# First-layer projections reordered, with the first unit's row maxima issued between the last tiles' projections

### What is the reference?

```python
mod = (_silu(L0_c) @ L0_wmod).reshape(2, 6, 1, -1)
sa, ca, ga, sb, cb, gb = (mod[:, 0], ..., mod[:, 5])
ga = (2 * (ga >= 0) - 1) * jnp.maximum(jnp.abs(ga), 0.25)
gb = (2 * (gb >= 0) - 1) * jnp.maximum(jnp.abs(gb), 0.25)
h = _layernorm(x, axis=-1) * (1 + ca) + sa
x = x + ga * attention0(h, w_qkv, w_out)        # softmax(causal(q k^T / 4)) v, then @ w_out
h = _layernorm(x, axis=-1) * (1 + cb) + sb
x = x + gb * ffn0(h, ...)                       # silu(gate) * up, quantized weights
...                                             # layer 1: the same with rope, grouped keys, ternary weights
```

### Which lines change?

Layer 0 projects the pieces of its first two tiles in the order u = 0, 2, 1, 3 over both tiles, the first unit's pieces first, with four PSUM banks in use for them; these are stored and loaded for unit 0 before the rest is stored. From the second piece of tile 2 on, two maxima tasks (with two banks instead of three) follow each piece and each half of values, 22 of the 40 in all. The other 18 follow the last projection, each with one gate group or two modulation groups. The gates are limited by VectorE and multiplied into the weights by GpSimd in the last unit of layer 0. The columns of the query and key weights are reordered on their way in, so that in device memory the four heads of one feature lie beside each other: query and key loads have wider rows, and keys take three loads a unit instead of six, in both layers. ScalarE evaluates one small Exp ahead of the first unit, in both layers. The ones under the key parts of two slots are written at the start.

```diff
+K_RUNS = [(0, 0, 3), (3, 0, 2), (5, 0, 1)]
+LOADED = (TERMS + len(K_RUNS)) * 16
...
+FIRST_ORDER = ([(0, 0), (0, 2), (0, 1), (0, 3), (1, 0), (1, 2), (1, 1), (1, 3)]
+               + [(n, u) for n in range(2, NTILE) for u in range(4)])
...
+V_AFTER = {(1, 2): 0, (1, 3): 1, (2, 3): 2, (3, 3): 3}
+TURN_AFTER = {(0, 1): 1, (1, 2): 2, (1, 3): 3}
+FIRST_RING = [5, 7]
+def piece_bank(p):
+    return 2 + p % (4 if p < EARLY_PIECES else 3)
...
+def maxima_at(n, step):
+    first = 2 * (6 * (n - EARLY) + step - 1)
+    return range(first, first + 2) if first >= 0 else ()
+OVERLAPPED = 2 * 6 * (NTILE - NTILE // B) - 2
...
# SyncE
-                        if L:
-                            sp.dma_start(ks[DK * t:DK * (t + 1), bass.ds(slot, 1), 0], ...
-                        else:
-                            sp.dma_start(ks[DK * t:DK * (t + 1), bass.ds(slot, 1)], ...
+                    for t, part, n in K_RUNS:
+                        rows = slice(DK * t, DK * (t + n))
+                            sp.dma_start(ks[rows, bass.ds(slot, 1)].rearrange("p o h q -> p (o h q)"),
+                                         kd[L, part:part + n, bass.ds(b, 1), bass.ds(g * GROUP * DK, GROUP * DK)]
+                                         .rearrange("s o (d h) q -> s d (o h q)", h=GROUP)).then_inc(s["ld"], 16)
...
+                if L == 0:
+                    store_parts(0, (0, 2))
+                    store_parts(1, (0, 2))
+                    stored_first((0, 2))
+                    load(0, 0)
+                    store_parts(0, (1, 3))
+                    store_parts(1, (1, 3))
+                    sp.wait_ge(s["ld"], LOADED)
+                    load(1, 1)
+                    stored_first((1, 3))
+                    store_parts(2)
+                    store_parts(3)
...
# TensorE
-                if L == 0:
-                    gates()
-                pe.wait_ge(s["ld"], LOADED)
-                for i in range(NTASK):
-                    use_bank(L, 0, 0, 0, i, i)
-                    if L == 0 and i % 3 == 1 and i // 3 < len(late):
-                        mm = modulation(*late[i // 3], 0)
+                    for p, (n, u) in enumerate(FIRST_ORDER):
+                        project_first(n, u)
+                        first_maxima(n, u)
+                        if (n, u) in V_AFTER:
+                            for j in range(2):
+                                project_v(0, V_AFTER[n, u], (j,))
+                                first_maxima(V_AFTER[n, u], QU[0] + j)
+                        if (n, u) in TURN_AFTER:
+                            turn_in(TURN_AFTER[n, u])
...
+                    for i in range(OVERLAPPED, NTASK):
+                        after = i - OVERLAPPED
+                        use_bank(0, 0, 0, 0, i, i)
+                        if after < len(gates):
+                            gate(*gates[after])
+                        elif after < len(gates) + len(late) // 2:
+                            for g in late[2 * (after - len(gates)):2 * (after - len(gates)) + 2]:
+                                mm = modulation(*g, 0)
...
+                    pe.wait_ge(s["mx_red"], NTASK)
                     pe.wait_ge(gate_out, 2 * B)
-                    pe.wait_ge(mod_ready, 2)
...
# values(), called from unit 0's third step on
+                if k == 0 and L == 0 and isinstance(unit, int) and unit == 0:
+                    pe.wait_ge(mod_ready, 2)
# ScalarE, ahead of exps(L, 0)
+                act.wait_ge(consts, 1)
+                act.activation(rms[:, 0, 0:1], ones[:, :], ACT.Exp)
...
# VectorE
+            key_ones(0)
+            key_ones(1)
...
+                    if L == 0 and last and k == 0:
+                        dve.wait_ge(gate_out, 2 * B)
+                        for i in range(2 * B):
+                            floor_gate(i)
+                    if L == 0 and last and k - 1 in O_MUL_AT:
+                        dve.wait_ge(wo_ready, B * (O_MUL_AT[k - 1] + 1))
...
# GpSimd
-                if L == 0:
-                    floor_gates()
                 attend(L, 0, first=True)
-                if L == 0:
-                    gate_weights()
```

More of the change, by code:

```diff
@@ L44 @@
 KROWS = M_ROW + PARTS
-LOADED = 2 * TERMS * 16
+K_RUNS = [(0, 0, 3), (3, 0, 2), (5, 0, 1)]
+assert [first + i for _, first, n in K_RUNS for i in range(n)] == K_PART
+LOADED = (TERMS + len(K_RUNS)) * 16
 SLOTS = 3
@@ L124, with piece, bank_free, value_bank @@
 TURN_AT = {PV_LAG + 2: 1, KT + PV_LAG + 2: 0}
+FIRST_ORDER = ([(0, 0), (0, 2), (0, 1), (0, 3), (1, 0), (1, 2), (1, 1), (1, 3)]
+               + [(n, u) for n in range(2, NTILE) for u in range(4)])
+def piece(L, n, u):
+    return 3 * n + u if L else FIRST_ORDER.index((n, u))
+EARLY_PIECES = FIRST_ORDER.index((2, 0))
+V_AFTER = {(1, 2): 0, (1, 3): 1, (2, 3): 2, (3, 3): 3}
[3 more added lines that the diff above has]
+    return 2 + p % (4 if p < EARLY_PIECES else 3)
+def bank_free(p):
+    return max([q + 1 for q in range(p) if piece_bank(q) == piece_bank(p)], default=0)
+def value_bank(n, j):
+    return 6 + (j if n < EARLY else 0)
+def value_bank_free(n, j):
+    return max([2 * m + i + 1 for m in range(n + 1) for i in range(2)
+                if (m, i) < (n, j) and value_bank(m, i) == value_bank(n, j)], default=0)
+def maxima_at(n, step):
+    first = 2 * (6 * (n - EARLY) + step - 1)
+    return range(first, first + 2) if first >= 0 else ()
+OVERLAPPED = 2 * 6 * (NTILE - NTILE // B) - 2
 EARLY = NTILE // B
@@ L158, in uses_before, with ring_bank @@
     return NTASK if isinstance(unit, int) and unit == 0 else unit * USES + NTASK - 1
-def ring_bank(before, n):
+def ring_bank(L, before, n):
+    if L == 0 and isinstance(before, int) and before == 0:
+        return FIRST_RING[n % len(FIRST_RING)]
     return 1 + ((before if isinstance(before, int) else NTASK - 1) + n) % BANKS
@@ L391, in _, with store_parts @@
                     sp.dma_start(rope[:, 1, :], rope_sin).then_inc(rope_in, 16)
-                def store_parts(n):
+                def store_parts(n, pieces=range(QU[L])):
                     b, half, rows = n // QH, n % QH, GROUP * DK
-                    for u in range(QU[L]):
-                        sp.wait_ge(s["q_parts"], QU[L] * n + u + 1)
+                    for u in pieces:
+                        sp.wait_ge(s["q_parts"], piece(L, n, u) + 1)
                         if u < 2:
@@ L434, in rows_out, with stored_first @@
                                          mpart[:, half, part, :]).then_inc(s[f"mr{half}"], 16)
[L436 to L446, removed]
+                def stored_first(pieces):
+                    for n in range(2):
+                        for u in pieces:
+                            sp.wait_ge(s["q_out"][n][u], OUT[u])
+                if L == 0:
[10 more added lines that the diff above has]
+                    store_parts(3)
+                else:
+                    store_parts(0)
+                    store_parts(1)
+                    stored_first(range(QU[L]))
+                    load(0, 0)
+                    store_parts(2)
+                    store_parts(3)
+                    sp.wait_ge(s["ld"], LOADED)
+                    load(1, 1)
                 rows_out(0, 0)
@@ L506, in _, with gate @@
             pe.wait_ge(consts, 1)
[L508 to L516, removed]
+            def gate(L, b, i):
+                for k in range(CH):
+                    mm = pe.matmul(ps[:, GATE_BANK[2 * L + b], i * D:(i + 1) * D], csb[:, L, k, b, :],
+                                   modulation_weights(L, (GA, GB)[i], k), start=(k == 0), stop=(k == CH - 1))
+                if i:
+                    mm.then_inc(gate_mm, 1)
             def group_sums(i):
@@ L552, in project, with project_first @@
                 project_v(L, n)
+            def project_first(n, u):
+                s, p = S[0], piece(0, n, u)
+                pe.wait_ge(s["p_hT"], CH * (n + 1))
+                if bank_free(p):
+                    pe.wait_ge(s["q_rest"], bank_free(p))
+                for k in range(CH):
+                    mm = pe.matmul(ps[:, piece_bank(p), :], w0[:, k, P * u:P * (u + 1)], hT[:, n % 2, k, :],
+                                   start=(k == 0), stop=(k == CH - 1))
+                mm.then_inc(s["q_mm"], 1)
             def project_qk(L, n):
@@ L564, in project_qk, with project_v @@
                     mm.then_inc(s["q_mm"], 1)
-            def project_v(L, n):
+            def project_v(L, n, halves=range(2)):
                 s, w = S[L], (w0, w1)[L]
                 v_at, v_n = (2 * D, D) if L == 0 else (D + KV_HEADS * DK, KV_HEADS * DK)
-                for j in range(2):
+                for j in halves:
                     if n == 0 and L:
                         pe.wait_ge(S[0]["d_add"], 2 * (NTILE - 1) + j + 1)
-                    if n >= 1:
+                    if L == 0 and value_bank_free(n, j):
+                        pe.wait_ge(s["v_ev"], value_bank_free(n, j))
+                    if L and n >= 1:
```

(179 more changed lines are left out.)

161 lines of the change are left out of this document (73 added, 88 removed).

### What did one profiled run look like?

How to read it: one execution, slowest core, us unless ns; L and a number is a source line. 1 busy time by engine, 2 the same in 40 slices (tenths; PEclk the granted TensorE clock), 3 DMA queues, 4 the chain that set the end, 5 groups by cost and what they waited for, 6 DMA issues and landing times. The chain is left out here.

```text
span 1001.3 us, 17810 instructions
## 1 busy us (share of the span) xinstructions
PE 886.2 (89%) x5079; PEld 467.0 (47%) x5084; DVE 741.7 (74%) x1807; ACT 481.3 (48%) x706; POOL 326.2 (33%) x476
## 2 busy tenths in 40 slices
PE   5998999999999977879889479999999999588895
PEld 3665433334443453636546223333334334467775
DVE  6739898989986657373458888898988875567664
ACT  2540666666666533122123415666666666265442
POOL 1349142221222105444614511221122223034355
PEclk9995899999999999899999757999999999899998
DMA  8494542355500061000001533101111000000001
GB/s 299 120 205 54 66 55 41 36 64 64 64 0 2 1 226 42 1 0 1 0 1 40 118 79 42 33 18 34 42 40 40 1 1 1 1 0 1 22 22 43
DMA packets 43863, 48.06 MB, mean 48 GB/s; under 512 B 8096, under 2 KB 37920, under 8 KB 43552
## 3 DMA queue, kind: packets, MB, share of 16 engines
q1 hardware_dynamic: 43808, 47.35, 22.6%
HBM read 34.61 MB, written 12.32 MB: 47 GB/s over the span
## 5 line engine op out<-in xcount | busy, mean ns | idle before, releaser
L935 ACT ACTIVATE shared<-ps 128x1024 f32<-128x1024 f32 (+3 forms) x384 | 297.3, 811 | 170.3 <-PE ps L629 167.6
L613 PE MATMUL ps<-ks_a,qs_a 96*128 96x512 bf16 (+3 forms) x768 | 230.6, 353 | 20.7 <-ACT vall_a L921 9.8
L1139 DVE TENSOR_REDUCE mraw<-ps 128x1 f32<-128x512 f32 (+2 forms) x352 | 228.0, 681 | 26.8 <-PE ps L618 17.9
L1463 POOL TENSOR_SCALAR_AFFINE_SELECT shared<-shared 128x256 f32<-128x256 f32 x256 | 102.9, 408 | 393.2 <-ACT shared L935 390.0
L629 PE MATMUL ps<-qs_a,ks_a 99*128 99x512 bf16 (+3 forms) x768 | 181.0, 329 | 4.8 <-DVEq L1078 3.5
L647 PE MATMUL ps<-shared,vbuf 128*32 128x512 f32 (+3 forms) x1536 | 163.2, 498 | 1.4 <-POOL shared L1463 0.5
L613 PEld LDWEIGHTS ps<-ks_a,qs_a 96*128 96x128 bf16 x768 | 71.0, 102 | 192.0 <-DVE mraw L1139 88.6
L1136 DVE CUSTOM_DVE_ANT_0 ps<-ps,causal 128x384 f32<-128x384 f32 (+1 forms) x256 | 152.5, 652 | 5.8 <-PE ps L613 4.2
L712 PE MATMUL ps<-hT,qs_a 128*128 128x512 f32 x192 | 92.5, 632 | 14.6 <-DVE shared L1320 14.4
L629 PEld LDWEIGHTS ps<-qs_a,ks_a 99*128 99x128 bf16 x768 | 64.3, 98 | 71.3 <-ACT shared L935 43.0
L716 PE MATMUL ps<-hp,gu1r 128*128 128x512 f32 x256 | 65.3, 412 | 14.4 <-DVE qs_a L1372 7.3
(11 more groups left out here) (152 smaller groups left out, 1156.0 us busy)
## 6 DMA issues: line engine op xcount, KB each, us to landing
qs_a<-q_parts SPq DMA_DIRECT2D x96, 128.0 KB, 3.8
ks_a<-k_parts SPq DMA_DIRECT2D x48, 128.0 KB, 5.9
q_parts<-shared SPq DMA_DIRECT2D x16, 192.0 KB, 2.8
q_parts<-attn_a SPq DMA_DIRECT2D x16, 192.0 KB, 2.8
xres<-in_x SPq DMA_DIRECT2D x4, 512.0 KB, 8.6
ks_a<-in_guT SPq DMA_DIRECT2D x1, 2048.0 KB, 11.5
out<-xres SPq DMA_DIRECT2D x4, 512.0 KB, 3.0
shared<-in_wmod SPq DMA_DIRECT2D x1, 1536.0 KB, 14.9
```

The lines of the kernel that those rows point to most:

```text
L613: mm = pe.matmul(ps[:, bank, n * j:n * (j + 1)], qs[0:M_ROW, slot, half, h, P * q:P * (q + 1)], ks[0:M_ROW, slot, 0 if L else h, at:at + n ...
L935: act.activation(prob[:, k % RING, 2 * pair:2 * pair + 2, 0:TILE - off], ps[:, 4 + 2 * pair:6 + 2 * pair, 0:TILE - off], ACT.Exp).then_inc ...
L1139: dve.tensor_reduce(mraw[:, int(kind == "tail"), heads[0]:heads[-1] + 1, half * KT + q], ps[:, bank, 0:m * len(heads)].rearrange("p (h k) ...
L1463: pool.affine_select(out=v, in_=v, compare_op=ALU.is_ge, fill=0.0, base=0, pattern=[[0, 2], [1, P]], channel_multiplier=-1).then_inc(s["dg ...
```

### How long did it take before?

| | before |
|---|---|
| median of 3 runs | 1003.5 us (1003.22 to 1004.72) |
| the profiled execution's own time | 1003.02 us |
| its span in the profile | 1001.3 us |
| mean granted TensorE clock | 0.938 of full speed |
| TensorE busy | 886.2 us (89%) |
| VectorE busy | 741.7 us (74%) |
| ScalarE busy | 481.3 us (48%) |
| GpSimd busy | 326.2 us (33%) |

### Faster or slower?

Slower: a run takes 0.74% more time than it did.

| | before | after |
|---|---|---|
| median | 1003.43 us (4 runs) | 1011.3 us (1010.57 to 1013.05, 4 runs) |
| ratio of after to before, 95% interval | | 1.0074 [1.0061, 1.0087] |
| span of the profiled execution | 1001.3 us | 1009.9 us |
| mean granted TensorE clock | 0.938 | 0.937 |
| VectorE busy | 741.7 us | 750.0 us |

What follows compares the result with a forecast made beforehand. Projections were taken as bound by TensorE, the maxima up to the first scores by VectorE. Terms: 10 (earlier first scores) + 2 (early Exp) - 1 (gate limits) = 11 us off, giving 992.5 us, range 987 to 1000 us.

Steps and rivals of the forecast that it cites:

- the wider loads: Query and key loads of the attention units: said to shorten transfers that the units do not wait for; no term in the sum.
- The rival in which TensorE stalls on this load: Before first scores: unit 0's load lands late, TensorE stalls 5 us or more, 1007 us in all; slower had chance 0.05.
- its other steps: After the stall: half clock stretches gates and remaining tasks to the old length; gate limits hold up the last unit 5 us.
- the gate limits: Layer 0's last unit: about 10 us of VectorE where it idles; 1 us charged for output projections waiting for weights.
- first scores: End of the maxima stage in layer 0: expected at 91 to 92 us, 10 us earlier than before.
- The overlap of maxima and projections: Projection stage: 22 tasks fit into VectorE's idle time with 15 us of reductions; projections and overlapped maxima end near 71 us.
- where 7 were forecast: Projection stage: the matmuls of the 22 overlapped tasks add an estimated 7 us to TensorE.
- The 18 remaining tasks: Behind the last projection, with the gates among them: 20 us to the first scores, an estimate.
- The early Exp: Ahead of the first unit in each layer: takes the 1.28 us table load off the path, twice at best.

### Why the prediction of a faster kernel was wrong

The main cause: the change asks for the first attention unit's queries and keys (unit 0's load) at about 44 us, and they land at 60.7. The maxima tasks that need them stand in TensorE's program ahead of the next projections, so it stands for 16.73 us, and from 50 to 60 us no engine computes. The forecast was 992.5 us, measured were 1011.3; of these 18.8 us, this wait is 16.7. It also costs about 2.9 us more: the granted clock is 0.50 when work begins again, and the first maxima and four projections take 5.9 us (60.67 to 66.57), where the same instructions took 3.05 us at full clock in the run without the wait (55.65 to 58.70).

- **The load's time was the step that failed.** The prediction called the wider loads transfers that the units do not wait for and put nothing in the sum. That is so in the steady part, not for the first unit once its maxima stand between projections. The rival in which TensorE stalls on this load was named, at 5 us or more and 1007 us in all, with chance 0.05 for a slower kernel. Its first step is what happened, at three times the size; its other steps are not: the gates and remaining tasks took 22 us behind the last projection, where before it was 38.7 with all 40 tasks, and the gate limits cost 1.75 us net and not 5.
- **About half of the wait, 8.0 us, is the shape of the key loads.** One load of 48 rows written as 3 parts by 16 rows ran on three transfer engines, one of 32 rows on two of the same; the fullest engine carried 33 of the 96 rows of 8 KB, one after the other, in 15.2 us (47.0 to 62.2 us, with no stores beside it). With six loads of 16 rows instead, all 16 engines worked, the wait was 8.73 us and the kernel took 1004.6 us. With the merged loads kept and only the rows laid at one stride in device memory, the wait was 8.88 us and the time 1006.5 us. Holding back the stores beside the merged load left the wait at 17.68 us and the time at 1015.0 us, so their traffic is not it. The Trainium skill, page "DMA: Bandwidth & Descriptors", section "Why a DMA increments its semaphore by 16 and not by 1", states that a transfer takes as many engines, up to 16, as divide the slowest dimension (the outermost of an access pattern) that is not 1 on both sides, and the lowest-numbered ones of the 16. By that rule the loads take 3, 2 and 16 engines; the trace agrees, with chains of 33, 33, 17 and thirteen times 1 row.
- **The other half, 8.7 us, is the load's plain length.** Its data is ready at about 40 us, and with six key loads its 1.5 MB, at 131 to 146 GB/s, landed at 53.3 us; TensorE was there at 44.6. Wider rows did not make the load much faster: before, with rows of 1 and 2 KB, it moved at 114 to 123 GB/s, as the windows of before show (last two columns):

```profile
53.00:57.00 4.00, 4.00 (x10) 1.71 (x9) 1.09 (x2) 3.29 (x7) 3.27 (x3) 1.00 1.12 123
57.00:61.00 4.00, 4.00 (x15) 2.54 (x14) 1.68 (x3) 1.20 (x2) 1.23 (x2) 1.00 1.12 114
```

  This length could have been worked out beforehand: 1.5 MB at these rates are 13 us, beginning when the last of the needed pieces is stored. What sets the rate is not settled. Each of these loads writes 16 partitions, and with loads of 48 and 32 rows the rate reached 164 GB/s at equally busy engines (48 to 52 us of the run with one stride). The Trainium skill, page "SBUF — State Buffer", section "Door 1: The DMA port swizzle", states that the rate depends on how many of 16 ports the written partitions reach, that partitions 0 to 15 reach four of them, and that the rate then tends to about 109 GB/s; the measured 114 to 146 are above it. No run varied the number of partitions alone.
- **The wait is what is lost, not a cover for other work.** With six key loads, the maxima started one tile later (10 tasks between the projections instead of 22) and all of tile 0's pieces stored ahead of the load, the wait was gone, first scores came at 98.4 us and the kernel took 1001.9 us, ratio 0.9982 [0.9968, 0.9996] to the kernel before. By the ratios that is 0.9% faster than the change, some 9 us. The later start and the earlier stores were not run apart.
- **The overlap of maxima and projections does save time.** With six key loads and no task between the projections first scores came 10.25 us later than with 22 (113.27 against 103.02 us) and the kernel took 1015.7 us, 11.1 more; TensorE waited 9.0 and 8.7 us before the first scores in the two. The forecast was 10 us too, but against the kernel before. Against that one, first scores without the 16.7 us would be 8.5 us earlier, and 4.0 of these come from an earlier start that the prediction did not have.
- **Sizes in that stage were off, and cancel by luck.** Projections start 4 us earlier (14.87 against 18.86 us), because TensorE no longer waits for tile 1's normalised rows before it projects tile 0; this was not seen. The wait, in the trace of before:

```profile
17.13 1.94 PE L547 MATMUL ps<-ident,xn 128*128 128x128 f32 x8 [4.00 <-DVE xn L1062]
```

  From there to the last projection the stage has 12 us more of work and small waits, besides the wait for the load, where 7 were forecast: 87.8 us at its end, less 16.7 and 14.9, are 56.2, against 44.0 before. Of these 12 us 2.9 are the half clock after the wait. The 18 remaining tasks then took 22 us to the first scores, forecast 20. Less the 16.7 us alone, first scores would be at 93.0 us, forecast 91 to 92.
- **The early Exp gave once what was forecast at best twice.** Between the first scores and the last unit's first turn of attention output layer 0 gained 1.38 us, about the 1.28 us of the table load; no run took the early Exp out alone. In layer 1 the table load also left its place ahead of the first exponential, but from the first scores to the end both traces take 394.6 us.
- **The gate limits in the last unit cost about what was charged.** They take VectorE 14.2 us (324.8 to 339.0 us), forecast 10, and the first addition to the residual stands behind them; the two turns of attention output on TensorE lie 2.6 us further apart, and 0.85 us of it comes back by layer 1's first maxima. Charged was 1 us, measured 1.75 net. The prediction read VectorE as idle from one stretch of 5 us (320 to 325 us); from 325 to 340 us it was busy for 7.7 of 15 us in the kernel before. With six key loads and the limits split in two halves the turns were 1.6 us closer and the kernel was not faster (1006.8 us, against 1004.6 with all four at the start).

### What carries over to other kernels?

Work pulled ahead of its old place takes its inputs with it: before counting a gain, work out when the input is ready and how long its transfer takes at the rate that this kernel's own windows show, and set that against the moment at which the in-order engine asks. When transfers are merged, look at the pattern's slowest dimension on both sides and at the busy share of the transfer engines; here three wider key loads on three engines landed 7.3 us later than six narrower ones on sixteen (60.7 against 53.3 us). A load put ahead of stores can also hold up whoever waits for these stores: with no maxima between the projections, ScalarE waited 11.05 us for such a store and TensorE 8.99 us behind it.

### What did the runs show of the hardware that was not expected?

- A load of 48 rows of 8 KB, its source written as 3 by 16, used 3 of 16 transfer engines; the same load from rows at one stride kept them at 0.96 of 16 together with its neighbours.
- A row of 8 KB took 0.31 us with one engine at work and about 0.44 with three (merged loads, no stores beside them), and 0.94 with all 16 on the same 16 partitions (six key loads).
- With TensorE idle in its wait the granted clock fell from 2.4 to 1.2 GHz: 0.60 on average from 45 to 50 us and 0.50 from 50 to 65. It was at 0.85 from 65 to 70, after work had begun again at 60.7, so the first overlapped pieces ran at half speed on top of the wait.
